# The turn of outputs moved between the two pairs of scores in the full attention of a two-layer block

## The diff under test

In the full attention (`causal` is false) a group with a turn of outputs gets another order of steps. The turn no longer stands ahead of the group's maxima and scores, but behind the first pair of scores and one maximum; the second pair and the remaining maximum follow it. The causal attention, and groups without a turn, keep their order. ScalarE's copy of the turned outputs and the numbering of the banks move with the list.

```diff
+        turned = []
         if previous and g == 2:
-            steps.append(("turn_out", 1, 1))
+            turned.append(("turn_out", 1, 1))
         if g == half + 2:
-            steps.append(("turn_out", 0, 0))
+            turned.append(("turn_out", 0, 0))
+        if causal:
+            steps += turned
...
+        if turned and not causal:
+
+            middle = len(now) // 2 + 1
+            steps += now[:len(now) // 2] + [("scores", g, 0)] + now[len(now) // 2:middle] + turned
+            steps += [("scores", g, 1)] + now[middle:]
+            continue
         steps += now[:len(now) // 2]
         for x in range(PAIRS):
             steps.append(("scores", g, x))
         steps += now[len(now) // 2:]
```

## The program it belongs to

```python
x = x + attn_a(layernorm(x))     # causal attention, 16 heads of 8
x = x + ffn(layernorm(x))        # 8 experts, the top 2 of each token
x = x + attn_b(layernorm(x))     # full attention, 16 heads of 8
x = x + ffn(layernorm(x))

# attn_b
q, k, v = (x @ w.T + b).reshape(b, h, t, d)
q, k = rope(q), rope(k)
scores = einsum('bhqd,bhkd->bhqk', q, k) / sqrt(d)
p = softmax(scores, axis=-1)
o = einsum('bhqk,bhkd->bhqd', p, v)
return o.transpose(0, 2, 1, 3).reshape(b, t, m) @ wo.T + bo
```

## The kernel as it stood

| what | value |
|---|---|
| time, median of 3 | 1620.28 us |
| the profiled execution's own time | 1619.31 us |
| its span | 1617.6 us |
| TensorE matmul busy | 1510.8 us (93%) |
| VectorE busy | 1364.4 us (84%) |
| ScalarE busy | 1162.9 us (72%) |
| GpSimd busy | 288.6 us (18%) |
| granted TensorE clock, mean | 0.962 |

### Its profile

One profiled execution on the slowest core, in us unless ns is written; L12 is line 12 of the kernel. 1 busy time (PEld: TensorE's weight loads), 2 busy tenths in 40 slices (PEclk: granted clock), 3 DMA queues, 4 the chain that ended last, 5 costly groups with the idle time before them and its releaser, 6 DMA issues. The chain is left out here.

```text
span 1617.6 us, 32884 instructions
## 1 busy us (share of the span) xinstructions
PE 1510.8 (93%) x11680; PEld 659.7 (41%) x11680; DVE 1364.4 (84%) x3342; ACT 1162.9 (72%) x2360; POOL 288.6 (18%) x545
## 2 busy tenths in 40 slices
PE   6499999999999799974999999999999999998998
PEld 3234444444444266741233333333333333324766
DVE  6888888888888168885999999999999999963887
ACT  4527777767777667763288887888788878886776
POOL 5812222222222211133002000000000000001110
PEclk9859999999999999987699999999999999998999
DMA  5521111111110000029341121111112121000000
GB/s 154 147 80 32 53 42 36 58 32 57 38 44 21 2 1 1 1 39 145 63 106 32 32 31 32 32 32 31 32 31 32 32 32 21 13 2 1 14 21 20
DMA packets 102291, 65.76 MB, mean 41 GB/s; under 512 B 63448, under 2 KB 87128, under 8 KB 102128
## 3 DMA queue, kind: packets, MB, share of 16 engines
q1 hardware_dynamic: 102128, 63.67, 18.2%
HBM read 46.06 MB, written 17.56 MB: 39 GB/s over the span
## 5 line engine op out<-in xcount | busy, mean ns | idle before, releaser
L1254 DVE TENSOR_REDUCE ab_maxima<-ab_psA 128x1 f32<-128x512 f32 x1024 | 632.4, 682 | 24.2 <-PE ab_psA L1309 22.1
L1212 ACT ACTIVATE ab_weights<-ab_psB 128x512 f32<-128x512 f32 x1024 | 528.5, 602 | 107.7 <-PE ab_psB L1360 107.5
L1212 ACT ACTIVATE aa_weights<-aa_psB 128x512 f32<-128x512 f32 (+1 forms) x640 | 303.3, 560 | 89.9 <-PE aa_psB L1360 89.5
L1360 PE MATMUL ab_psB<-Q,K 64*128 64x512 bf16 x2048 | 271.8, 377 | 0.1
L1309 PE MATMUL ab_psA<-K,Q 64*128 64x512 bf16 x1024 | 252.2, 396 | 20.9 <-DVE ab_maxima L1221 18.4
L1382 PE MATMUL ab_psO<-ab_weights,ab_values 128*9 128x512 f32 x2048 | 267.8, 595 | 0.4 <-ACT ab_weights L1212 0.4
L1254 DVE TENSOR_REDUCE aa_maxima<-aa_psA 128x1 f32<-128x512 f32 (+2 forms) x384 | 226.1, 639 | 49.2 <-PE aa_psA L1309 48.1
L1309 PEld LDWEIGHTS ab_psA<-K,Q 64*128 64x128 bf16 x1024 | 76.6, 93 | 282.9 <-DVE ab_maxima L1254 235.4
L1309 PE MATMUL aa_psA<-K,Q 64*128 64x512 bf16 (+3 forms) x768 | 181.4, 343 | 8.5 <-DVE aa_maxima L1254 1.3
L1360 PE MATMUL aa_psB<-Q,K 64*128 64x512 bf16 (+3 forms) x1536 | 171.5, 326 | 0.1
L1382 PE MATMUL aa_psO<-aa_weights,aa_values 128*9 128x512 f32 (+3 forms) x1536 | 154.7, 490 | 8.3 <-ACT aa_weights L1212 6.6
(11 more groups left out here) (155 smaller groups left out, 1530.6 us busy)
## 6 DMA issues: line engine op xcount, KB each, us to landing
Q<-q_parts_b SPq DMA_DIRECT2D x288, 32.0 KB
K<-k_parts_b SPq DMA_DIRECT2D x288, 32.0 KB
Q<-q_parts_a SPq DMA_DIRECT2D x64, 96.0 KB
K<-k_parts_a SPq DMA_DIRECT2D x64, 96.0 KB
q_parts_a<-qk_split SPq DMA_DIRECT2D x24, 128.0 KB, 2.4
k_parts_a<-qk_split SPq DMA_DIRECT2D x24, 128.0 KB, 2.4
q_parts_b<-qk_split SPq DMA_DIRECT2D x24, 128.0 KB, 2.8
k_parts_b<-qk_split SPq DMA_DIRECT2D x24, 128.0 KB, 3.2
```

The lines of the kernel that those rows point to most:

```text
L1212: act.activation(weights[:, weight_slot(b, r, unit), 0:n], psB[:, at % SCORE_SLOTS, 0:n], ACT.Exp, scale=SCALE).then_inc(b_read, 1)
L1254: dve.tensor_reduce(maxima[:, s].rearrange("p (j t) h -> p j t h", t=KB)[:, j:j + pairs, qt, half:half + 1], bank[:, 0:pairs * n].rearrang ...
L1360: mm = pe.matmul(psB[:, slot, at:at + CHUNK - n0], span(K[q], n, e, x, P * kb, P), span(Q[q], n, e, x, CHUNK * h + n0, CHUNK - n0), start= ...
```

## Measured

New time over old: 1.0048, so close to no change.

The changed kernel takes 1627.57 us (median of 9 runs, 1623.84 to 1629.57) against 1618.96 us for the kernel before on the same chip. The ratio, of the means, is 1.0048, with a 95% interval of 1.0037 to 1.0059: about 7.8 us slower (the medians lie 8.6 us apart). The granted clock of TensorE was 1.00 in each 50 us stretch from 900 to 1400 us, as before the change, so the clock isn't where the loss comes from in the full attention.

A forecast was written before the change was run, and what follows sets the result against it. VectorE's maxima were taken to bound the full attention; TensorE's path stayed 3.05 us, bank wait gained against unpaired maxima, the gap moving one group on. Leaning slightly down, it gave 1619.5 us, no change, range 1611 to 1626.

The forecast's parts named there:

- VectorE lives from three banks: Full attention, group with the turn inside: VectorE has at most three filled banks, 1.86 us, to live on.
- the turn's 0.59 us: Full attention: the turn of outputs, moved inside the group, still takes TensorE 0.59 us there.
- the gap only moves to the next group's first maximum: VectorE's 0.57 us idle at the turn goes, but returns behind the next weighing, keeping its size.
- a maximum alone about 0.2 us: TensorE's path after the change: each of two maxima without a neighbour, around the turn, takes about 0.2 us.
- 3.05 us: TensorE's path from one weighing's end to the next group's first maximum: 3.05 us before and after the change.
- The gain set against it: The fourth maximum's 0.20 us bank wait is gained, against third and fourth maximum no longer running side by side.
- The prediction's strongest way to a slower end: Half-array to whole-array changes cost drains, and lone maxima 0.2 us more in all: 30 x 0.2 = 6 us, 1626 us.

## Looking back

### Why the prediction was wrong

The prediction was 1619.5 us, in a range of 1611 to 1626 us; the kernel took 1627.57 us. The main cause: a maximum and a score matmul use 64 of the 128 rows of TensorE's array, so two of them run side by side, while the turn of outputs and the weighing use all 128. The changed order leaves one maximum alone on each side of the turn, beside an empty half of the array. In each of 30 groups that makes TensorE's path 0.24 us longer, 3.295 us against 3.055 us, 7.2 us of the 7.8 us that the kernel lost. Two kernels show it that differ only in whether the third maximum stands ahead of the turn, alone, or behind it, beside the fourth; both cut the first exponential of the group to 128 of its 512 columns, so that no score bank is late. Alone, the path is 3.28 us and the kernel takes 1625.23 us, ratio 1.0031 (1.0019 to 1.0042); side by side, 3.07 us and 1621.06 us, ratio 1.0006 (0.9997 to 1.0016).

- That VectorE lives from three banks, that the turn's 0.59 us can't be absorbed, and that the gap only moves to the next group's first maximum, was right. The gap was 0.57 us before and is 0.60 us after, one group later.
- The step that failed is the term "a maximum alone about 0.2 us", taken twice. It counts the 0.21 us that a place on the array takes (four scores on two halves take 0.43 us) and puts at nothing the time until a whole-array step behind it can start. Measured is 0.30 to 0.31 us each, about 0.1 us more. The sum with the measured terms, rounded, is 0.23 + 0.43 + 0.31 + 0.59 + 0.46 + 0.31 + 0.98 = 3.31 us, and not 3.05 us.
- Against the kernel before, two lone maxima at 0.61 us stand in place of a pair at 0.40 us, which is 0.21 us, or one more place; the second half of the scores adds 0.03 us.
- The gain set against it was small. The fourth maximum's wait for a bank, 0.20 us ahead of its weight load, was counted as gained. But the pair took 0.40 us before the change, and takes 0.31 us where no bank holds it up, so less than 0.1 us was there to be gained, and one more step from half to whole array costs as much again.
- The prediction's strongest way to a slower end was this very cause, drains and lone maxima, priced at 0.2 us a group, 6 us or 1626 us. It is what happened, and was priced a little too low.
- Splitting the late maxima is not costly as such. With the turn back ahead of them and the same split, the kernel took 1619.13 us, ratio 0.9999 (0.9987 to 1.0011): the lone maximum shared the array with the next score matmul, which started at the same moment.
- Nor is the turn's place between the scores by itself: with both late maxima behind the second pair of scores and the short exponential, next to nothing was lost (the 1.0006 above). But with the full exponential the ratio was 1.0050 (1.0033 to 1.0066). There the second of the late score matmuls had to wait for a bank and started 0.23 us behind its neighbour, and the last maximum was left alone once more.

The Trainium skill, in "TensorEngine Tiling (Array Packing)", Key Properties, states that different tiles of the array can load weights and multiply in parallel, and that a change of tiling mode drains the engine. The trace agrees with the first: two half-array matmuls share about 0.21 us. The second fits the 0.31 us that a half-array matmul with a whole-array step behind it takes, but isn't shown as the reason: the weight load of the turn, too, starts only with the turn itself, at 1015.50 us in the changed kernel and after 0.37 us of idle time, and no run tells the two apart.

### What to carry to other kernels

Where matmuls use half of the array, count them in pairs between two whole-array steps: an odd one ahead of a whole-array step costs a whole place, here 0.21 us, and the change to the whole array another 0.1 us or so, paired or not, while a pair that is split between two such steps, with other half-array matmuls to fill the gaps, cost nothing here. Before a step is moved into such a stretch, write the steps as places with two halves, and check what each next matmul's output bank waits for: a late bank on one half can shift all later pairs up to the next whole-array step. And where a step only moves along an engine that has almost no slack, expect the gap to move with it.

### What the runs showed of the hardware that was not expected

A wait on one half of the array didn't stay local. With both late maxima behind the second pair of scores, the second of those score matmuls started 0.23 us late, and the two maxima behind the pair took 0.52 us, not 0.31; two further score matmuls were all that stood between. And with the turn ahead of everything and the maxima split around the second pair, the half beside the lone maximum was taken by the next score matmul at once: both have a start at 1013.22 us.
